# A fused four-layer kernel: overlapped batches get a second gate and up pair, gated rows turned one half behind, and another order at the batch ends

**Profiler page.** The page is one execution under the profiler, slowest core; times in us unless marked ns, Lnnn a source line. Parts: engine busy times, 40 slices in busy tenths (PEclk is TensorE's granted clock), DMA queues, the critical chain, the costliest instruction groups (busy, mean ns, idle before and its releaser), DMA issues.

```text
span 1775.5 us, 24197 instructions
## 1 busy us (share of the span) xinstructions
PE 1500.4 (85%) x8186; PEld 720.3 (41%) x8186; DVE 1283.3 (72%) x2202; ACT 750.4 (42%) x1316; POOL 468.6 (26%) x438
## 2 busy tenths in 40 slices
PE   2278687891889998459989999998899999999998
PEld 1144444551555555312223233222444544544544
DVE  6887778636899999499988788874655555555555
ACT  5263535223444444327767777775122222222221
POOL 4212111101566666431000000000233233233222
PEclk7589898995999999769999999999999999999999
DMA  5211212114355555366210302126000000000000
GB/s 170 73 43 51 78 49 64 54 32 139 116 168 177 173 172 160 116 144 122 43 27 1 61 0 35 20 49 124 19 1 0 24 0 0 24 0 0 24 12 13
DMA packets 115030, 114.29 MB, mean 64 GB/s; under 512 B 59448, under 2 KB 87352, under 8 KB 114944
## 3 DMA queue, kind: packets, MB, share of 16 engines
q1 hardware_dynamic: 108896, 94.10, 19.3%
q0 software_dynamic: 5760, 18.88, 4.1%
q10 hardware_dynamic: 288, 0.20, 0.1%
HBM read 59.53 MB, written 31.46 MB: 51 GB/s over the span
## 4 chain that ended last, share of the span: by engine, by line
PE 56%; DVE 28%; DMA 5%; issue 4%; ACT 4%; SPq 1%; POOL 1%; DVEq 0%; ACTq 0%; POOLq 0%
PE PS L1971 18%; PE PS L1994 9%; PE PS L830 7%; PE PS L1435 5%; PE PS L1424 5%; PE PS L1415 4%; DVE WORK L1562 4%; PE PS L845 3%; DVE WORK L1813 2%; DVE WORK L1831 2%; DVE WORK L1814 2%; PE PS L1984 2%; ACT BIG L1333 1%; DVE WORK L1805 1%; DMA WORK<-in_L_ffn_down_w_dram 1%
## 5 line engine op out<-in xcount | busy, mean ns | idle before, releaser
L1971 PE MATMUL PS<-BIG 128*128 128x512 f16 x1536 | 340.5, 382 | 8.8 <-DVE BIG L2049 4.6
L1562 DVE TENSOR_REDUCE WORK<-PS 128x2 f32<-128x1024 f32 x256 | 304.4, 1218 | 48.4 <-PE PS L1415 47.8
L1333 ACT ACTIVATE BIG<-PS 128x512 f32<-128x512 f32 x512 | 278.5, 598 | 102.9 <-PE PS L1424 102.8
L1971 PEld LDWEIGHTS PS<-BIG 128*128 128x128 f16 x1536 | 151.0, 98 | 189.7 <-issue 7.8
L1415 PE MATMUL PS<-BIG 128*128 128x512 f16 x512 | 200.2, 398 | 27.7 <-DVE WORK L1562 18.8
L1424 PE MATMUL PS<-BIG 128*128 128x512 f16 x512 | 196.0, 385 | 7.6 <-ACT BIG L1333 3.0
L830 PE MATMUL PS<-BIG,WORK 128*128 (+1 forms) x1152 | 182.6, 316 | 4.8 <-DVE WORK L865 4.8
L1994 PE MATMUL PS<-BIG 128*128 128x512 f16 x768 | 173.8, 379 | 1.8 <-DVE BIG L2069 1.8
L1907 ACT ACTIVATE WORK<-PS 128x512 f32<-128x512 f32 x64 | 38.2, 597 | 304.9 <-PE PS L1971 304.9
L2049 DVE SCALAR_TENSOR_TENSOR BIG<-PS,WORK 128x512 f32<-128x512 f32 x64 | 44.1, 690 | 138.8 <-ACT WORK L1907 138.8
L1435 PE MATMUL PS<-BIG 128*32 128x512 f32 x1024 | 136.0, 604 | 3.8
(11 more groups left out here) (244 smaller groups left out, 2283.5 us busy)
## 6 DMA issues: line engine op xcount, KB each, us to landing
wdq_scratch<-WORK SPq DMA_DIRECT2D x48, 256.0 KB, 3.5
WORK<-in_L_ffn_w_dram SPq DMA_DIRECT2D x32, 352.0 KB, 3.6
y_scratch<-WORK SPq DMA_DIRECT2D x40, 256.0 KB, 2.9
BIG<-BIG SPq DMA_DIRECT2D x96, 64.0 KB, 2.3
X<-in_x_dram SPq DMA_DIRECT2D x4, 1024.0 KB, 9.0
WORK<-in_L_ffn_w_dram SPq DMA_DIRECT2D x16, 256.0 KB, 3.1
WORK<-in_L_ffn_gate_w_dram SPq DMA_DIRECT2D x16, 256.0 KB, 3.8
WORK<-in_L_ffn_up_w_dram SPq DMA_DIRECT2D x16, 256.0 KB, 3.7
```

What stands on the lines that cost most here:

```text
L1333: nc.scalar.activation(PB[:, tp, 2 * h + j, :], BBANK[j], ACT.Exp, scale=SOFT_SCALE).then_inc(exp_ok, 1)
L1562: v.tensor_reduce(MXU[:, g % 2, c:c + 2], APAIR[h % 2], AX_X, ALU.max, negate=True).then_inc(max_ok, 1)
L1971: ins = nc.tensor.matmul(bank[b], fxT[:, p, a, k * P:(k + 1) * P], w[:, c, l, k, :], start=(i == 0), stop=(i == 3 * KD - 1))
```

**Timings so far.**

| | us |
|---|---|
| median of 3 runs (lowest, highest) | 1772.19 (1771.68, 1775.64) |
| the profiled execution: its own time | 1777.08 |
| the profiled execution: its span | 1775.5 |
| busy: TensorE / VectorE / ScalarE / GpSimd | 1500.4 / 1283.3 / 750.4 / 468.6 |
| stretch of the three overlapped rounds | about 95 to 343 |
| stretch of the last round, shared expert alone | about 343 to 400 |

**Reference program.**

```python
# layer 0, "xattn": per batch b, on ctx (512 x 128)
Q, K = h @ Wq.T, h @ Wk.T
sim = (Q @ K.T, summed over 4 heads) / (sqrt(32) * 4)
threshold = top_k(sim, 153)[0][:, :, -1:]          # per row, the 153rd largest of 512
A = sigmoid(sim) * (sim >= threshold)
A = (A + swapaxes(A, -1, -2)) * 0.5
x = x + tanh(g_xattn[0]) * ((1 - gamma) * layernorm(x) + gamma * A)
# layer 0, "ffn": shared expert, width 704 = two halves of 352; the routed part adds 2 of 8 experts
x = x + tanh(g_ffn[0]) * (routed(n) + silu(n @ sw1) * (n @ sw3) @ sw2)      # n = layernorm(x)
```

**Modification.** Three things are done in the overlapped rounds. Halves 1 to 4 of a round alternate between pair 0 and pair 1, and TensorE issues gate and up of half i ahead of the transpose of half i-1 (ScalarE takes the SiLU of half i ahead of the copy of half i-1); halves 5 to 7 stay as they were, in pair 0. In the last round all halves are issued this way. At the end of a round the similarities of the next batch move out of the last half: TensorE now turns the last gated rows and the first input rows of the next round, and then alternates two down products with two pairs of similarities; VectorE computes the reciprocal deviations and the first normalized tile ahead of the last low part, and makes the low part of the first input tile ahead of the statistics of the search; ScalarE follows the same order.

```diff
@@ -327,6 +327,8 @@
                 for i, dst in enumerate((qT, kT)):
                     act.wait_ge(qk_mm, b * 2 + (i + 1))
                     nc.scalar.activation(dst, ABANKS[i], ACT.Copy).then_inc(qk_sb, 1)
+
+            def similar(b):
                 for r in range(R):
                     act.wait_ge(sim_mm, b * R + (r + 1))
                     nc.scalar.activation(sim[:, r, :], ABANKS[r % 2], ACT.Copy).then_inc(sim_sb, 1)
@@ -343,6 +345,7 @@
                                          bias=BE[:, bass.ds(b * R + r, 1)]).then_inc(xmix, 1)
 
             head(0)
+            similar(0)
             act.wait_ge(gw_mm, 1)
             nc.scalar.activation(gwT[:, 0, :], bank[7][:, 0:KD * E], ACT.Copy, scale=W_SCALE).then_inc(gw_hi, 1)
             sigmoids(0, range(R))
@@ -352,16 +355,21 @@
                 split_hi(act, h, E - 2 + h, range(NCH))
 
             head(1)
+            similar(1)
             for b in range(1, B):
                 t0 = (b - 1) * R
                 if b > 1:
                     act_thi(act, SH, NEAR, 1, 2 * t0 - 1)
                 act_hi(act, SH, NEAR, t0 % 2, t0)
+                if b > 1:
+                    similar(b)
                 for i in range(2 * R):
                     t, h, u = t0 + i // 2, i % 2, 2 * t0 + i
-                    if i > 0:
+                    if i > 0 and i not in BEHIND[b]:
                         act_thi(act, SH, NEAR, 1 - h, u - 1)
-                    act_sil(act, SH, NEAR, h, u, 0)
+                    act_sil(act, SH, NEAR, h, u, pair_of(b, i))
+                    if i in BEHIND[b]:
+                        act_thi(act, SH, NEAR, 1 - h, u - 1)
                     if h == 0 and t + 1 < t0 + R:
                         act_hi(act, SH, NEAR, (t + 1) % 2, t + 1)
                     if i < 2:
@@ -380,9 +388,9 @@
                 act.wait_ge(xn_st[p], 8 * (TT - R))
             for i in range(2 * R):
                 t, h, u = TT - R + i // 2, i % 2, 2 * (TT - R) + i
-                if i > 0:
+                act_sil(act, SH, HOME, h, u, pair_of(B, i))
+                if i in BEHIND[B]:
                     act_thi(act, SH, HOME, 1 - h, u - 1)
-                act_sil(act, SH, HOME, h, u, h)
                 if h == 0 and t + 1 < TT:
                     act_hi(act, SH, HOME, (t + 1) % 2, t + 1)
                 if i >= 1:
@@ -390,6 +398,11 @@
             act_thi(act, SH, HOME, 1, 2 * TT - 1)
 
         ABANKS = [bank[2], bank[4]]
+        BEHIND = [()] + [range(1, R + 1)] * (B - 1) + [range(1, 2 * R)]
+
+        def pair_of(b, i):
+
+            return i % 2 if b == B or i <= R else 0
 
         def a_tensor(pe):
             pe.wait_ge(ident_ok, 1)
@@ -409,9 +422,9 @@
                     nc.tensor.matmul(ABANKS[i], wqkT[:, i, :], ctxT[:, bass.ds(b * S, S)],
                                      start=True, stop=True).then_inc(qk_mm, 1)
 
-            def similarities(b):
+            def similarities(b, rows):
                 pe.wait_ge(qk_sb, b * 2 + 2)
-                for r in range(R):
+                for r in rows:
                     if r >= 2:
                         pe.wait_ge(sim_sb, b * R + (r - 1))
                     nc.tensor.matmul(ABANKS[r % 2], qT[:, r * P:(r + 1) * P], kT, start=True, stop=True).then_inc(sim_mm, 1)
@@ -460,7 +473,7 @@
                 pe_tx(SH, near(t), t % 2)
 
             project(0)
-            similarities(0)
+            similarities(0, range(R))
             pe.wait_ge(gatew_in, 16)
             for k in range(KD):
                 ins = nc.tensor.transpose(bank[7][:, k * E:(k + 1) * E], gatew[:, k * P:(k + 1) * P], ident[0:E, 0:E])
@@ -475,22 +488,31 @@
                 project(b)
 
             next_batch(1)
-            similarities(1)
+            similarities(1, range(R))
             for b in range(1, B + 1):
                 t0 = (b - 1) * R
                 if b > 1:
                     turn_hidden(2 * t0 - 1)
+                turn_rows(t0)
+                if b > 1:
                     finish(2 * t0 - 2)
+                    if b < B:
+                        similarities(b, (0, 1))
                     finish(2 * t0 - 1)
-                turn_rows(t0)
+                    if b < B:
+                        similarities(b, (2, 3))
                 if b == 1:
                     pe.wait_ge(split_l, 2 * NCH)
                 for i in range(2 * R):
                     t, h, u = t0 + i // 2, i % 2, 2 * t0 + i
-                    if i > 0:
+                    if i > 0 and i not in BEHIND[b]:
                         turn_hidden(u - 1)
+                    if b < B and i == 1:
+                        pe.wait_ge(sim_sb, b * R + R)
                     pe.wait_ge(SH.tx_lo, t + 1)
-                    pe_hg(SH, near(t), t % 2, E - 2 + h, 0 if b < B else h)
+                    pe_hg(SH, near(t), t % 2, E - 2 + h, pair_of(b, i))
+                    if i in BEHIND[b]:
+                        turn_hidden(u - 1)
                     if h == 0:
                         logits(t)
                         if t + 1 < t0 + R:
@@ -505,8 +527,6 @@
                         next_batch(b + 1)
                     if i > 1:
                         finish(u - 2)
-                    if b + 1 < B and i == 7:
-                        similarities(b + 1)
             finish(2 * TT - 2)
             turn_hidden(2 * TT - 1)
             finish(2 * TT - 1)
@@ -667,14 +687,11 @@
 
             def enter(t0):
 
+                rsqrt(link, MV[:, t0:t0 + R, 1], RSTD[:, t0:t0 + R], R)
+                norm(t0)
                 if t0:
                     y_in(t0 - 2)
                     low(2 * t0 - 1)
-                rsqrt(link, MV[:, t0:t0 + R, 1], RSTD[:, t0:t0 + R], R)
-                norm(t0)
-                norm(t0 + 1)
-                if t0:
-                    y_in(t0 - 1)
 
             search_start(0)
             for n in range(TRIES):
@@ -689,34 +706,39 @@
                 t0 = (b - 1) * R
                 u = 2 * t0
                 enter(t0)
+                dve_lo(dve, SH, NEAR, t0 % 2, t0)
+                norm(t0 + 1)
+                if t0:
+                    y_in(t0 - 1)
                 search_start(b)
-                dve_lo(dve, SH, NEAR, t0 % 2, t0)
                 search_step(0)
-                half(u, t0, 0)
+                half(u, t0, pair_of(b, 0))
                 search_step(1)
-                half(u + 1, t0, 0)
+                half(u + 1, t0, pair_of(b, 1))
                 search_step(2)
-                half(u + 2, t0, 0)
+                half(u + 2, t0, pair_of(b, 2))
                 window((0, 1))
-                half(u + 3, t0, 0)
+                half(u + 3, t0, pair_of(b, 3))
                 window((2, 3))
                 pick_threshold()
-                half(u + 4, t0, 0)
+                half(u + 4, t0, pair_of(b, 4))
                 check_threshold(b)
                 adjacency(b)
-                half(u + 5, t0, 0)
+                half(u + 5, t0, pair_of(b, 5))
                 mix(b, (0, 1))
-                half(u + 6, t0, 0)
+                half(u + 6, t0, pair_of(b, 6))
                 mix(b, (2, 3))
-                half(u + 7, t0, 0)
+                half(u + 7, t0, pair_of(b, 7))
 
             t0 = TT - R
             enter(t0)
+            dve_lo(dve, SH, HOME, t0 % 2, t0)
+            norm(t0 + 1)
+            y_in(t0 - 1)
             for p in range(2):
                 link(v.memset(HOME.hid[:, p, I:KI * P], 0.0))
-            dve_lo(dve, SH, HOME, t0 % 2, t0)
             for i in range(2 * R):
-                half(2 * t0 + i, t0, i % 2)
+                half(2 * t0 + i, t0, pair_of(B, i))
                 if i >= 2:
                     fast_lo(dve, 7, LATE, (i - 2,))
             y_in(TT - 2)

```

**After the run.** The edit hardly moved the run time (-0.31%).

The change made the kernel a little faster: the median went from 1774.61 us (1771.68 to 1781.39, 12 runs) to 1770.34 us (1766.63 to 1778.54, 12 runs), a ratio of 0.9969 with a 95% interval of 0.9954 to 0.9984. By that ratio it is 5.5 us (2.8 to 8.2), by the two medians 4.3 us, where 20.5 us were forecast.

What follows compares the result with a forecast made beforehand. VectorE's threshold search was taken to set the pace in first parts, TensorE in second parts. Gains of 16, 2 and 2.5 us, 20.5 us all on the path, gave 1752 us, range 1741 to 1764.

Steps and rivals of the forecast that it cites:

- The step of the prediction that failed: Overlapped and last rounds: the summed gain of 20.5 us is all on the path, since routing starts when the last round ends.
- The step on the ends of the rounds: Round ends: low part moved ahead, first gate and up under the statistics; 0.7 us for each of three rounds, 2 us.
- The step on the waits: Overlapped rounds: gate and up of halves 1 to 4 under search steps removes 16 of VectorE's 17.8 us SiLU wait.
- The last round: Last round: TensorE's waits of 1.5 us for input rows and 1.4 us for gated rows go, 2.5 us of 2.9.
- The opposite case named beforehand: Before second parts: TensorE idles longer, returns at low clock, costing 28 us, time near 1780 us; chance of slower 0.05.

**Why the prediction missed: the direction was right, the size was not.**

The forecast was 1752 us (1741 to 1764), a gain of 20.5 us made of 16 us of VectorE's waits in the first parts of the rounds, 2 us at the ends of the rounds and 2.5 us in the last round. The kernel took 1770.34 us, 5.5 us (2.8 to 8.2) faster than before by the ratio and 4.3 us by the medians.

In what follows a round's first part is VectorE's threshold search up to its first window, the second part goes on to the round's last gate and up pass, and the end goes on to the next round's statistics (after the third round, to the first gate and up pass of the last round). A stall is the time by which a VectorE instruction took longer than others of the same line and shape. Stretches and stalls are sums over three rounds, from one profile of each kernel.

**The main cause.** The change moves VectorE's small steps under GpSimd's subtractions, and the stalls take back much of what the waits give. The step of the prediction that failed is the one that took all that VectorE no longer waits as gained: its sum put stalls at nothing and does not mention GpSimd. In the profiles VectorE's stalls in the overlapped rounds rose from 12.4 to 20.8 us with the change, every one of them beside an instruction of GpSimd. The same change was also timed with three amounts of GpSimd reads. By the medians, with a fill in place of each subtraction it gained 17.1 us (1760.39 to 1743.32 us), with one subtraction 4.3 us (1774.61 to 1770.34 us), and with each subtraction made twice it lost 6.4 us (1792.73 to 1799.09 us). The profiles agree for the doubled subtractions (7.9 us lost at the end of the last round, against 10.1 us gained with one). They don't for the fill: there the change gained 11.0 us, hardly more than 10.1. There the second parts grew by 3.7 us, and the profiled execution of the kernel before with the fill was 6.2 us below its median. So the size of the effect between fill and one subtraction rests on the times alone.

**The step on the ends of the rounds failed in sign.** It said that 0.7 us would be gained at each of three ends. They took 47.4 us before and 53.0 us with the change. The change computes the reciprocal deviations ahead of the first normalized tile, and TensorE transposes that tile ahead of the down products, so twelve dependent VectorE steps stand before TensorE's work. VectorE's timeline with the change, end of the first round (L163 to L165 are repeated steps of the reciprocal deviations, L655 makes the normalized tile):

```profile
164.05 1.45 DVE L163 TENSOR_TENSOR NEWT<-RSTD 128x4 f32<-128x4 f32 x1
165.54 1.08 DVE L164 TENSOR_TENSOR NEWT<-NEWT 128x4 f32<-128x4 f32 x1
166.65 0.16 DVE L165 SCALAR_TENSOR_TENSOR RSTD<-NEWT,RSTD 128x4 f32<-128x4 f32 x1
...
167.44 0.55 DVE L655 TENSOR_SCALAR BIG<-X,MV,RSTD 128x512 f32<-128x512 f32 x1
```

GpSimd (L255, the subtractions) and TensorE (L842, the transpose of the normalized rows) in the same stretch, with the change:

```profile
163.96 2.64 POOL L255 TENSOR_TENSOR BIG<-WORK,BIG 128x704 f16<-128x704 f32 x2 [5.47 <-ACT BIG L238]
```

```profile
168.04 0.66 PE L842 MATMUL PS<-ident,BIG 128*128 128x128 f32 x4 [2.17 <-DVE BIG L655]
```

And before, GpSimd and VectorE (L640, the addition of a down product, L845) at the same place of the round:

```profile
165.62 2.64 POOL L255 TENSOR_TENSOR BIG<-WORK,BIG 128x704 f16<-128x704 f32 x2 [5.47 <-ACT BIG L238]
```

```profile
167.25 0.75 DVE L640 SCALAR_TENSOR_TENSOR X<-PS,GATES,X 128x512 f32<-128x512 f32 x1 [2.64 <-PE PS L845]
```

GpSimd does the same two subtractions, 2.64 us, in both kernels. Before, VectorE sat idle under them and then read PSUM, and nothing was lost. With the change two steps of 0.16 us took 1.45 and 1.08 us there, the second of them until 166.62 us where the second subtraction ended at 166.60 us, and TensorE waited 2.17 us. In three ends the stalls are 5.8 us, the whole growth of 5.6 us; with GpSimd only filling, the ends took 47.4 us without the change and 47.3 us with it. With the steps moved ahead of the last half of each round, where VectorE waits anyway, the ends took 44.7 us and the kernel 1761.65 us, 8.7 us less by the medians than with the change as it is.

The Trainium skill, page "SBUF — State Buffer", section "Who interferes with whom", says that a VectorE instruction with two SBUF inputs contends with a GpSimd instruction that reads SBUF, not with one that only writes it. The traces agree: the multiplies of two SBUF tiles took 450 and 518 ns in the mean of nine where two and three of the nine met a subtraction, 162 and 161 ns with the fill, and the addition from PSUM (L640) was 0.75 us beside a subtraction and elsewhere alike. In this case's traces two-input steps are not the only ones: the normalization (L655), which reads one SBUF tile and two columns, took 1.89 us instead of 0.54 us beside a subtraction with the change, and 1.03 us beside a fill. All that was left of the stalls with the fill, 0.6 us before and 1.7 us with the change, is in such steps (tensor_scalar).

**The step on the waits was mis-sized and put down to the wrong part.** It credited 16 of the 17.8 us of VectorE's wait for the SiLU to the second pair. Only 9.2 us of that wait lay in the first parts; 7.7 us lay in the second parts, where the order stays, and 8.9 us were left after, none of it in the first parts. With the waits for ScalarE's copies the first parts held 13.7 us of waits, and with the whole change none is left in them. But with the second pair and the later transposes alone 13.1 us of the 13.7 stayed, and with the new order of the ends alone only 4.5 us: most of these waits came from the first gate and up pass of a round, which stood behind the search statistics and ran at the low clock (6.3 us in the second round of before, 3.7 us with the new order). The two parts overlap in what they save, which may be why they don't add up: the pair with the later transposes gave a ratio of 0.9977 to before, the new order of the ends 0.9972, both together 0.9969. The intervals of these ratios are too wide to tell that from chance. The first parts should have gained 13.7 us of waits and 2 us for the low part moved out of them; the stalls there rose from 3.3 to 8.7 us, which leaves 10.3 of the 15.7 us, and they gained 11.4 us (90.6 to 79.2 us).

**The last round** was forecast to gain 2.5 us; it took 52.5 us instead of 54.3, a gain of 1.8 us. The two waits of TensorE that the forecast counted, 2.9 us, are gone, but two others of 1.2 and 1.0 us came.

**The sum again**, with measured terms: 13.7 us of waits instead of 16, 2 us for the moved low part, 1.8 us instead of 2.5, makes 17.5 us, near the 17.1 us timed with the fill (whose profiles show 11.0 us); less the 8.4 us of added stalls it is 9.1 us, against 10.1 us at the end of the last round in the profiles. The times say 5.5 us (2.8 to 8.2); where the rest of a few us lies is not settled: behind the last round the profiles differ by 1.4 us, and the profiled execution was 2.5 us above its median before and 2.0 us below it with the change.

**The opposite case named beforehand**, TensorE idling longer and coming back at the low clock, is real but small, and it did not come where it was feared. All 24 gate and up passes of the overlapped rounds took 3.74 or 3.75 us with the change, while ten of them took 4.48 to 6.32 us before. At the third end the two down products took 5.73 us instead of 4.04 us behind an idle time of 2.67 us; at the first end an idle time of 2.17 us left the down product at the high clock (2.10 us). With GpSimd only filling, the second parts took 110.4 us with the change and 106.7 us without it. With the subtractions in place the second parts didn't grow (111.9 us against 114.3 us), which fits that the down product that opens them ran at the low clock in both, in every round (3.5 to 4.0 us before, 3.8 us with the change, 2.1 us at the high clock).

**What to carry to other kernels.**

Before an order of VectorE's work is changed, look at what GpSimd does under it: idle time of VectorE, or its reads of PSUM, may be hiding GpSimd's reads of SBUF, and small steps with two SBUF inputs moved there can grow from 0.16 us to over 1 us each. Chains of such steps belong where VectorE would wait anyway and never ahead of the first thing that TensorE needs; moving one such chain was worth 8.7 us here, more than the whole change (5.5 us). Of a wait that recurs in every round, find out which pass causes it before crediting it to a part of the change: here the first pass of the round caused most of it, and the extra bank pair alone removed 0.6 us of 13.7.

**What the runs showed of the hardware that was not expected.**

One GpSimd instruction stalls one short VectorE step, and the next GpSimd instruction stalls a next one: with two subtractions in a row (2.64 us) two steps of 0.16 us took 1.45 and 1.08 us, and with each subtraction made twice four steps took 1.46, 1.37, 1.07 and 1.00 us, with unstalled ones of 0.16 us between some of them. In this chain the loss follows the number and length of the GpSimd instructions that it meets, not the size of the VectorE steps.

Putting fills in place of 35 subtractions in the overlapped rounds, and of the 14 ahead of them, was worth 14.2 us to the kernel before (ratio 0.992) and about 25 us to the changed one (ratio 0.983 against 0.9969). Not all of that is stalls: the fill is also shorter than the subtraction (0.68 us against 1.52 us in the median), and in the profiles 9.5 and 8.6 us of the gains lie ahead of the overlapped rounds.
